# Two graph attention layers on one core: the first head's values in pieces, the node sum moved to GpSimd, fewer first compares on VectorE

**Profile.** The page is one execution under the profiler, slowest core; times in us unless marked ns, Lnnn a source line. Parts: engine busy times, 40 slices in busy tenths (PEclk is TensorE's granted clock), DMA queues, the critical chain, the costliest instruction groups (busy, mean ns, idle before and its releaser), DMA issues. The chain is left out here.

```text
span 1178.5 us, 31793 instructions
## 1 busy us (share of the span) xinstructions
PE 1105.8 (94%) x14053; PEld 1072.3 (91%) x14053; DVE 976.6 (83%) x1065; ACT 835.3 (71%) x750; POOL 40.3 (3%) x53
## 2 busy tenths in 40 slices
PE   7988899999999999999799976999999999997797
PEld 7988899999999999999699976999999999997685
DVE  4767999999999999997687759798898989986553
ACT  3876999999999999991233348566966966960452
POOL 1100000000000000000000000000000000000600
PEclk7998999999999999999799998899999999999799
DMA  8834011111011111100122110000101001001402
GB/s 333 332 123 160 38 38 38 38 38 38 38 38 41 43 59 44 38 2 3 49 95 72 64 48 1 37 2 38 37 2 37 37 2 37 2 2 54 143 37 107
DMA packets 22441, 70.17 MB, mean 60 GB/s; under 512 B 2854, under 2 KB 4139, under 8 KB 17451
## 3 DMA queue, kind: packets, MB, share of 16 engines
q1 hardware_dynamic: 22314, 68.23, 16.1%
HBM read 59.64 MB, written 8.59 MB: 58 GB/s over the span
## 5 line engine op out<-in xcount | busy, mean ns | idle before, releaser
L539 PE MATMUL ps<-a0parts,a0t_buf 128*128 128x99 bf16 (+1 forms) x4096 | 450.4, 225 | 9.9 <-DVE sums L347 6.7
L207 ACT ACTIVATE a0t_buf<-s,a0shift 128x2048 int8<-128x2048 f32 x222 | 422.9, 1989 | 11.2 <-PE ps L540 9.1
L539 PEld LDWEIGHTS ps<-a0parts,a0t_buf 128*128 128x128 fp8e4 x4096 | 384.1, 96 | 11.9 <-issue 11.3
L539 PE MATMUL ps<-a1parts,a1t_buf 128*128 128x195 bf16 x2048 | 366.4, 252 | 14.6 <-issue 14.6
L540 PE MATMUL ps<-a1parts,a1u_buf 128*128 128x195 bf16 x2048 | 366.3, 251 | 0.0
L207 ACT ACTIVATE a1t_buf<-s,a1shift 128x1024 int8<-128x1024 f32 x249 | 260.5, 1134 | 1.3 <-ACT a1shift L193 1.2
L540 PE MATMUL ps<-a0parts,a0u_buf 128*128 128x99 bf16 x2560 | 242.9, 208 | 0.0
L540 PEld LDWEIGHTS ps<-a0parts,a0u_buf 128*128 128x128 fp8e4 x2560 | 236.9, 96 | 0.0
L540 PE MATMUL ps<-a0parts,mask 128*128 128x99 bf16 x1536 | 214.8, 208 | 0.0
L539 PEld LDWEIGHTS ps<-a1parts,a1t_buf 128*128 128x128 fp8e4 x2048 | 198.5, 97 | 15.7 <-issue 15.2
L540 PEld LDWEIGHTS ps<-a1parts,a1u_buf 128*128 128x128 fp8e4 x2048 | 198.1, 97 | 0.5
(11 more groups left out here) (174 smaller groups left out, 1339.6 us busy)
## 6 DMA issues: line engine op xcount, KB each, us to landing
s<-s_rows SPq DMA_DIRECT2D x22, 1024.0 KB, 4.8
t_adj<-in_adj_t SPq DMA_DIRECT2D x16, 1024.0 KB, 7.1
t_xs<-in_x SPq DMA_DIRECT2D x16, 256.0 KB, 4.9
m_xs<-in_x SPq DMA_DIRECT2D x16, 256.0 KB, 2.7
x<-m_xs SPq DMA_DIRECT2D x16, 256.0 KB, 2.0
p_x<-x SPq DMA_DIRECT2D x4, 1024.0 KB, 9.4
out<-p_x SPq DMA_DIRECT2D x4, 1024.0 KB, 4.3
t_wt<-in_wt_seq SPq DMA_DIRECT2D x1, 1024.0 KB, 6.7
```

The lines of the kernel that those rows point to most:

```text
L207: act.activation(t_buf[:, half, jt, :].bitcast(i8), s1[:, b, half * QN:(half + 1) * QN], ACT.Sign, bias=shift[:, 0, b, jt:jt + 1], scale=- ...
L539: nc.tensor.matmul(out_t, t_tile, t_values, start=(jt == 0 and first_in_bank), stop=False)
```

**Old kernel.**

| | before |
|---|---|
| time, median of 3 runs | 1178.92 us (1175.57 to 1181.55) |
| profiled execution, time | 1180.23 us |
| its span in the profile | 1178.5 us |
| TensorE busy | 1105.8 us (94%) |
| VectorE busy | 976.6 us (83%) |
| ScalarE busy | 835.3 us (71%) |
| GpSimd busy | 40.3 us (3%), 53 instructions |
| mean granted TensorE clock | 0.965 of full speed |
| layer 0's attention products, first to last start | 97.3 to 558.0 us |
| layer 1's attention products, first to last start | 701.4 to 1081.8 us |

**Reference program.**

```python
h = relu(layernorm(x));  x = x + layer0(h, adj)     # 16 heads of 32
h = relu(layernorm(x));  x = x + layer1(h, adj)     # 8 heads of 64

# one head of either layer
e   = leaky_relu(s1[:, None] + s2[None, :], 0.2)
att = softmax(where(adj > 0, e, very_negative), axis=-1)
out = att @ values
# layer0: elu(out @ W_out + b_out);  layer1: elu(out), then four dense layers
```

**Modification.** Three things. A layer's first head gets its value parts in more pieces, cut at tiles 2 and 8 (layer 0) or 4, 8 and 12 (layer 1), each made just behind the chunk before it; the next chunk's compare always goes ahead of `rest`, and in layer 0 the input of `ratio` (`zr`) is made one chunk earlier. The sum over the nodes is taken in `middle` by GpSimd, one tile at a time, four tiles behind the power. In layer 1's first unit VectorE compares tiles 2, 3 and 6 instead of 2, 3, 6, 7, 10, 11 and 14; ScalarE compares the other four.

```diff
-    FIRST = 4
+    CUTS = (0, 2, 8, NT) if mean is None else (0, 4, 8, 12, NT)
+    PIECES = len(CUTS) - 1
...
             def split_first(n):
-                tiles = (slice(0, FIRST), slice(FIRST, NT))[n]
+                tiles = slice(CUTS[n], CUTS[n + 1])
                 for c in range(3):
                     if c:
                         dve.wait_ge(weighted, WEIGHT_STEPS * n + c)
                     weigh(0, 0, c, tiles).then_inc(weighted, 1)
...
                     masks(m, b, half, c)
-                    if first_unit and c < FIRST // CH:
-                        pass
-                    elif c < NC - 1:
+                    if c < NC - 1:
                         compare(m, b, half, c + 1)
...
                     rest(m, b, half, c)
-                    if first_unit and c < FIRST // CH:
-                        if c == FIRST // CH - 1:
-                            split_first(1)
-                        compare(m, b, half, c + 1)
-                    if first_unit and c == FIRST // CH:
+                    if first_unit and CH * (c + 1) in CUTS[1:-1]:
+                        split_first(CUTS.index(CH * (c + 1)))
+                    if first_unit and c == 1:
                         nc.vector.tensor_tensor(zr[:, :, :], sc[:, :, 0:H], gb, ALU.add).then_inc(shifted, 1)
...
-                    if mean is not None and not before and 2 <= n < 6:
-                        cols = slice(H // 4 * D1 * (n - 2), H // 4 * D1 * (n - 1))
-                        nc.vector.tensor_reduce(v_sum[:, cols], v[:, :, cols].rearrange("p t c -> p c t"), AX.X,
-                                                ALU.add).then_inc(v_summed, 1)
...
             def take_mean():
                 pe.wait_ge(lifted, 2)
-                pe.wait_ge(v_summed, 4)
...
-                    if u == 0 and c == FIRST // CH:
-                        pe.wait_ge(parts_ready, 2)
+                    if u == 0 and c and CH * c in CUTS:
+                        pe.wait_ge(parts_ready, CUTS.index(CH * c) + 1)
...
         @block.gpsimd
         def _(pool):
+            own = v_sum.rearrange("p (h d) -> p h d", d=D1)[:, :, 0:D]
+
+            def add_up(t):
+                pool.wait_ge(v_out, t + 1)
+                if t == 0:
+                    nc.gpsimd.tensor_copy(own, vh[:, t, :, 0:D]).then_inc(v_summed, 1)
+                else:
+                    pool.wait_ge(v_summed, t)
+                    nc.gpsimd.tensor_tensor(own, own, vh[:, t, :, 0:D], ALU.add).then_inc(v_summed, 1)
+
             for t in range(NT):
                 pool.wait_ge(ln[3], t + 1)
                 if t >= 2:
                     pool.wait_ge(xn_ready, t - 1)
                 nc.gpsimd.tensor_tensor(rstd[:, t % 2, :], var_eps[:, t % 2, :], half[:, 0:1],
                                         ALU.pow).then_inc(rstd_ready, 1)
+                if t >= 4:
+                    add_up(t - 4)
             pool.wait_ge(a_turned, NT)
             nc.gpsimd.memset(vh[:, :, :, D:D1], 1.0).then_inc(ones_set, 1)
+            for t in range(NT - 4, NT):
+                add_up(t)
...
-        attend(1, "a1", 8, 64, 2, (), (), (2, 3, 6, 7, 10, 11, 14), v1, e_col=e_col, mean=mean, prefetch_late=late)
+        attend(1, "a1", 8, 64, 2, (), (), (2, 3, 6), v1, e_col=e_col, mean=mean, v_sum=v_sum, prefetch_late=late)
```

More of the change, by code:

```diff
@@ L119, in attention @@
         elu_ready = sem(tag + "_elu_ready")
-        v_summed = sem(tag + "_v_summed")
         mean_made = sem(tag + "_mean_made")
@@ L257, in split_values @@
                         if c:
-                            dve.wait_ge(weighted, WEIGHT_STEPS * (h + 1) + c)
+                            dve.wait_ge(weighted, WEIGHT_STEPS * (h + PIECES - 1) + c)
                         weigh(m, b, c).then_inc(weighted, 1)
@@ L261, in split_values @@
                         if MT:
-                            dve.wait_ge(weighted, WEIGHT_STEPS * (h + 1) + 3)
+                            dve.wait_ge(weighted, WEIGHT_STEPS * (h + PIECES - 1) + 3)
                             negate(b, 0, MT // CH).then_inc(weighted, 1)
-                        dve.wait_ge(weighted, WEIGHT_STEPS * (h + 2))
+                        dve.wait_ge(weighted, WEIGHT_STEPS * (h + PIECES))
                         dve.sem_inc(parts_ready, 1)
             def split_first(n):
-                tiles = (slice(0, FIRST), slice(FIRST, NT))[n]
+                tiles = slice(CUTS[n], CUTS[n + 1])
                 for c in range(3):
@@ L275, in split_first @@
                     dve.wait_ge(weighted, WEIGHT_STEPS * n + 3)
-                    cut_at = sum(CH * k < FIRST for k in m_chunks)
-                    negate(0, *((0, cut_at), (cut_at, MT // CH))[n]).then_inc(weighted, 1)
+                    first, last = (sum(CH * k < at for k in m_chunks) for at in CUTS[n:n + 2])
+                    if first < last:
+                        negate(0, first, last).then_inc(weighted, 1)
+                    else:
+                        dve.sem_inc(weighted, 1)
                 dve.wait_ge(weighted, WEIGHT_STEPS * (n + 1))
@@ L507, in unit @@
                 if half == 0:
-                    pe.wait_ge(parts_ready, 2 * m + b + 2 if u else 1)
+                    pe.wait_ge(parts_ready, 2 * m + b + PIECES if u else 1)
                 for c in range(NC):
-                    if u == 0 and c == FIRST // CH:
-                        pe.wait_ge(parts_ready, 2)
+                    if u == 0 and c and CH * c in CUTS:
+                        pe.wait_ge(parts_ready, CUTS.index(CH * c) + 1)
                     if u == 1 and c == NC - 1 and mean is not None:
@@ L907, in middle @@
 def middle(nc, tag, x_dram, x2_dram, v, out_w, out_parts, out_b, w, wt, a_blk, w_parts, a_parts, z, e, xs, xn, h_parts, stats,
-           mv, var_eps, half, rstd, sc, v2, s_rows, s1_first, top, g, x_loaded, ident, ps, sem):
+           mv, var_eps, half, rstd, sc, v2, v_sum, s_rows, s1_first, top, g, x_loaded, ident, ps, sem):
     H, D = 8, 64
@@ L918, in middle @@
     ones_set = sem(tag + "_ones_set")
+    v_summed = sem(tag + "_v_summed")
     out_high = sem(tag + "_out_high")
@@ L1391, in build @@
         top, g = keep("top", [P, 1]), keep("g", [P, S2])
-        s_rows = sums[:, 512:1024]
+        s_rows, v_sum = sums[:, 512:1024], sums[:, NT * 65:NT * 65 + 8 * 65]
         x_loaded = [sem(f"x_loaded{k}") for k in range(4)]
@@ L1423, in attend @@
                           own("one_minus_e", [P, NT])]
-                if n:
-                    more["v_sum"] = sums[:, NT * (D + 1):NT * (D + 1) + H * (D + 1)]
                 attention(nc, tag, H, D, UNITS, m_chunks, dve_tiles, first_dve_tiles, mask, vv, sc, small, g, s_rows, s1_rows[n],
@@ L1451, in build @@
                    a_parts=[own(f"a{n}", [P, 2, KT, P], fp32r) for n in range(2)],
-                   z=own("z", [P, 2, F]), e=own("e", [P, 2, F]), half=half, v2=v1, **transform_parts(own))
-        attend(1, "a1", 8, 64, 2, (), (), (2, 3, 6, 7, 10, 11, 14), v1, e_col=e_col, mean=mean, prefetch_late=late)
+                   z=own("z", [P, 2, F]), e=own("e", [P, 2, F]), half=half, v2=v1, v_sum=v_sum, **transform_parts(own))
+        attend(1, "a1", 8, 64, 2, (), (), (2, 3, 6), v1, e_col=e_col, mean=mean, v_sum=v_sum, prefetch_late=late)
         with ExitStack() as part:
```

**Outcome.** New time over old: 0.9867, so faster.

| | before | after |
|---|---|---|
| time, median of 4 runs | 1178.72 us (1175.57 to 1181.55) | 1161.82 us (1159.23 to 1168.61) |
| ratio, 95% interval | | 0.9867 (0.9849 to 0.9884) |
| span of the profiled execution | 1178.5 us | 1160.0 us |
| TensorE / VectorE / ScalarE busy | 1105.8 / 976.6 / 835.3 us | 1099.8 / 968.8 / 839.4 us |
| GpSimd busy | 40.3 us | 60.1 us |

The account below looks back on a forecast made before the run. The prediction took VectorE's queue to set the pace in layer 1's first head, with TensorE the limit behind it. It summed 1178.9 - 10 - 3, middle stage 0, to about 1166 us, between 1159 and 1173.

Parts of the forecast that it names:

- VectorE's queue: Layer 1's first head: VectorE, busy all the time, sets the pace while TensorE has nothing to do.
- ahead of the head's last masks: Layer 1's first head: four node sums of about 3.7 us, 14.7 us, leave VectorE's queue before the last masks.
- The size of that term: Layer 1's first head: 10.8 us idle and some slow clock regained, less later start and remaining waits: about 10 us.
- The second value piece: Layer 1's first head: 1.78 + 3.60 us before the second chunk, cut in three; about 2 us stay before each chunk.
- The compares: Layer 1's first head: four compares of about 0.7 us, 2.7 us, leave VectorE's queue.
- the four signs: Layer 1's first head: ScalarE's four extra signs, about 1.1 us each, fit its 11 us of waiting for the ratio.
- The gain stays: Behind layer 1's first head TensorE is the limit, so the gain of about 10 us is kept.
- Layer 0: Start of the first layer: ScalarE's 7.1 us wait for the ratio's input shrinks about 4 us, counted as 3.
- The middle stage: Sixteen GpSimd adds, each following a tile's power, fit into steps of over 6 us: 0 us.
- The way to the slower side: Middle stage adds delay power or VectorE passes 1 us in 16 steps, first heads regain little: 1185 us; slower 0.04.

**Why the prediction was right, and where it was off.**

The prediction was 1166 us, between 1159 and 1173; the kernel takes 1161.82 us, 0.9867 of before (0.9849 to 0.9884).

**The main cause.** In layer 1's first head TensorE stood waiting for VectorE, above all for the drain: VectorE's pass that takes the products of a finished half of the queries out of PSUM. In the program a half fills all of PSUM, so TensorE can't begin the next half before its drain. The drain stood in VectorE's order behind the four node sums of about 3.7 us each. With the sums alone moved to GpSimd the kernel took 1170.69 us (0.9929 of before), and this head 58.2 us in place of 68.7; with the pieces and fewer compares too, 54.3.

**What kind of wait.** The prediction held VectorE's queue to be the limit and put the sums "ahead of the head's last masks". The engine was right, the step was not: in the larger of the head's two gaps TensorE wasn't waiting for masks. VectorE's timeline of the kernel before, around that gap:

```profile
726.22 1.22 DVE L332 TENSOR_TENSOR a1u_buf<-a1t_buf,mask 128x2048 uint16<-128x2048 uint16 x1
727.36 3.70 DVE L448 TENSOR_REDUCE sums<-v 128x130 f32<-128x2080 f32 x1
...
733.37 3.63 DVE L448 TENSOR_REDUCE sums<-v 128x130 f32<-128x2080 f32 x1
736.94 3.45 DVE L347 TENSOR_REDUCE sums<-ps 128x520 f32<-128x1560 f32 x2
```

And TensorE's, where each of the two gaps ends (idle time in brackets):

```profile
712.05 0.32 PE L539 MATMUL ps<-a1parts,a1t_buf 128*128 128x195 bf16 x1 [4.87 <-issue]
...
738.80 0.32 PE L539 MATMUL ps<-a1parts,a1t_buf 128*128 128x195 bf16 x1 [7.61 <-issue]
```

The second half's first u values were there at 727.4 us, but TensorE's next product starts at 738.80; half of the drain that starts at 736.94, two equal passes, ends at 738.7. This trace names nothing that ended the wait ("issue"); the trace of the kernel with the value pieces alone names the drain. A run that only put two of the sums behind the drain, with all work still on VectorE, all but closed that gap (0.94 us left of 7.61), but TensorE then waited 3.32 us for the drain after it, and layer 1 became only 4.4 us shorter (0.9979 of before, 0.9958 to 1.0000).

**The size of that term.** What the first head of layer 1 gives back was put at about 10 us and measured 14.4. Only the 10.8 us of idle time in three windows were counted, and "some" of the slow clock. The two gaps together were 12.5 us, of which 2.0 stay, a wait for the same drain, which now stands behind masks for which VectorE waits 1.67 us for ScalarE; that is 10.5. The other 3.9 are about what the half clock behind both gaps had cost: in 4 us at a clock of 0.50 to 0.53 the trace has 25 to 28 products, where it has 48 at 1.00.

```profile
712.00:716.00 4.00, 3.95 (x25) 3.55 (x26) 3.89 (x6) 3.47 (x5) 0.00 (x0) 0.50 0.00 0
...
740.00:744.00 4.00, 4.00 (x28) 3.58 (x27) 3.97 (x4) 4.00 (x5) 0.00 (x0) 0.53 0.00 0
744.00:748.00 4.00, 4.00 (x48) 4.00 (x46) 4.00 (x3) 4.00 (x5) 0.00 (x0) 1.00 0.01 4
```

An estimate from such counts, over the four windows with less than full clock and work in them, is 4.3 us, less about 0.5 by which the head's first product comes later behind the layer's mark (7.2 us before, 7.8 after).

**The pieces.** The second value piece, 5.4 us ahead of the second chunk, was named as a cause of waiting, and it was one: the smaller gap ends at 712.05, just behind the second chunk's u values (ready at 711.95), which stand behind that piece.

```profile
702.99 3.60 DVE L241 TENSOR_TENSOR a1parts<-a1parts 128x1560 f32<-128x1560 f32 x2
...
710.73 1.22 DVE L332 TENSOR_TENSOR a1u_buf<-a1t_buf,mask 128x2048 uint16<-128x2048 uint16 x1
```

But its worth hangs on the sums. The pieces alone left the time at 1177.20 us (0.9990, 0.9971 to 1.0009), with layer 1's first head 1.2 us longer, since TensorE then waited 11.4 us for the drain, and 2.5 us for masks behind the first sum: in that kernel the prediction's picture, sums that make masks late, does hold. With the sums gone, pieces and compares together take 3.9 us off this head (58.2 to 54.3), 3.1 of them with seven compares still on VectorE.

**The compares.** The prediction took 2.7 us off for four compares fewer. That part failed: the changed kernel with all seven compares takes 1160.82 us, and its first head 55.1 us in place of 54.3. VectorE has 3.5 us of waits for ScalarE in this head of the changed kernel, so those compares hardly set its end. That ScalarE has room for the four signs came true: its wait for the ratio there fell from 11.0 to 4.8 us.

**The gain stays.** From the end of the first head to the last attention product of layer 1 it is 319.0 us before and after, and in three of the four experiments: TensorE sets the pace there, as predicted, and what the head gives isn't given back.

**Layer 0.** Predicted 3 us, measured 3.3 by the trace (4.3 and 4.7 in the two other kernels with the pieces). ScalarE's wait for the ratio's input went from 7.1 to 2.8 us. In the kernel before the trace shows where that wait reached TensorE: ScalarE's signs came late, VectorE waited 2.47 us for them, and TensorE 2.13 us for the masks made from them.

```profile
106.33 0.51 ACT L180 ACTIVATE a0ratio<-sums,a0lift 128x256 f32<-128x256 f32 x1 [7.11 <-DVE sums L443]
...
108.77 1.23 DVE L322 TENSOR_TENSOR a0t_buf<-a0t_buf,mask 128x2048 uint16<-128x2048 uint16 x1 [2.47 <-ACT a0t_buf L207]
...
111.40 0.21 PE L539 MATMUL ps<-a0parts,a0t_buf 128*128 128x99 bf16 x1 [2.13 <-DVE a0u_buf L332]
```

In the kernel after, no wait of TensorE for masks there is longer than 0.5 us. That the earlier ratio alone, without the smaller pieces, makes the 3.3 us was not tried.

**The middle stage.** Predicted 0. With the sum moved alone the stretch from layer 0's last product to layer 1's mark is 136.1 us, as before. The way to the slower side (the power held up, or VectorE's passes slowed) was half there. VectorE's waits for the power stayed at 1.3 us in all; its scaling took up to 1.77 us in place of 0.54, yet the steps hardly lengthened: from the fifth power on GpSimd to the last it is 74.1 us before and 74.6 after, in steps of 6.2 to 7.5 us. The price put on that way doesn't add up: 16 steps of 1 us on 1178.9 make 1194.9, so 1185 would need 10 us given back by the first heads, not "a few".

**What to carry to other kernels.**

Before pricing work on a full engine by its sum, look up which single instruction of that engine the idle one waits for, and what stands ahead of it in the order: here a PSUM drain, not the next operand. Two waits on the same queue need not add: here closing the earlier one alone lengthened the later one, from 7.6 to 11.4 us, because its cause was still there. And count a wait with the slow clock behind it, all of both.

**What the runs showed of the hardware.**

VectorE's scaling of 128x512 in the middle stage took 0.536 to 0.550 us in all 16 steps of the kernel before, and 0.540 to 1.770 us after: longer wherever one of GpSimd's adds, or the copy that begins the sum, ran when it started. In the step below the add runs from 667.70 to 668.99, and the scaling, begun at 667.77 and shown above at 1.51 us, ends at 669.28, 0.29 behind it (GpSimd's spans in the profile are rough, but the other steps with an add alone give about 0.29 too; in the longest a memset follows the add, and the scaling ends 0.28 behind that); in a step without overlap it took 0.54. A VectorE pass with one input from PSUM (line 1057) that overlapped another add, from 605.50 on, took 0.69 us, as without. GpSimd's timeline:

```profile
667.19 0.55 POOL L976 TENSOR_TENSOR m_rstd<-m_var_eps,half 128x1 f32<-128x1 f32 x1 [4.87 <-DVE m_var_eps L555]
667.70 1.29 POOL L970 TENSOR_TENSOR sums<-sums,v 128x512 f32<-128x512 f32 x1
```

The Trainium skill, page "SBUF — State Buffer", section "Who interferes with whom", says that VectorE and GpSimd share a port pair as an exclusive lock, and that a scaling in a two-port mode that comes second is blocked until the other instruction ends. The trace agrees in kind: the scaling ends only behind the add, though by less (0.29 us) than its own 0.54. In which mode the scaling runs, no run here shows.

The add itself took 1.29 us on GpSimd, against 0.69 us for VectorE's passes over as many elements in the same stage.
